# A fused attention kernel: group 1's sums split around group 3's cast, two casts ahead of the weights' split, group 8's sums later, keys 3 and 5 in the outputs' bank

## The diff under test

Five moves, all in the head and the first steps of the loop. On ScalarE, group 1's sums are no longer all behind the cast of group 3: three of the four batches go ahead of it and the last behind it. The casts of groups 4 and 5 go ahead of the scaling and the cast of the query and key weights, and the cast of group 6 ahead of group 3's sums. On VectorE, group 8's sums go from ahead of the centring of key 1 to behind the copy of group 9's second pair of values. The projections of keys 3 and 5 go to `o_bank` instead of `qk_bank`. The waits follow: key 3 waits for the copy of the token weights out of `o_bank`, keys 3, 4 and 5 for the centring of the key before, queries 4 and 6 for one centring fewer, and the first output (`d` = 0) for one more, that of key 5.

```diff
-            return o_bank if s % 2 == 0 and which == KEY else qk_bank
+            return o_bank if which == KEY and (s % 2 == 0 or s in (3, 5)) else qk_bank
...
-            def sums(u):
+            def sums(u, batches=range(GROUP)):
 
-                for b in range(GROUP):
+                for b in batches:
...
-                last.then_inc(xsum_share_ready, 1)
+                if b == GROUP - 1:
+                    last.then_inc(xsum_share_ready, 1)
...
             high_part(1)
             high_part(2)
+            sums(1, range(0, 3))
             high_part(3)
-            sums(1)
+            sums(1, range(3, GROUP))
+            high_part(4)
+            high_part(5)
             act.wait_ge(wqk_loaded, DMA)
             nc.scalar.mul(wqk[:, QUERY, :], wqk[:, QUERY, :], INV_SQRT).then_inc(wq_scaled, 1)
             act.wait_ge(wq_scaled, 1)
             nc.scalar.copy(wqk_hi[:, :, :], wqk[:, :, :]).then_inc(wqk_hi_ready, 1)
-            high_part(4)
-            high_part(5)
+            high_part(6)
             sums(3)
-            high_part(6)
             high_part(7)
...
-                if s == 0:
-                    sums(SPAN)
-                elif exists(s + SPAN + 3):
+                if s > 0 and exists(s + SPAN + 3):
                     sums(s + SPAN + 3)
                 if s in (2, 4):
                     inverse(cb, 0)
                 centre(s + 1, KEY)
                 values(ub, 1)
+                if s == 0:
+                    sums(SPAN)
...
                     if s == 4:
+                        pe.wait_ge(qk_copied, 8)
+                    wait(pe, o_copied, s - 5)
+                elif s in (3, 5) and which == KEY:
+                    if s == 3:
                         pe.wait_ge(unary_copied, 1)
-                    wait(pe, o_copied, s - 5)
+                    pe.wait_ge(qk_copied, 2 * s)
                 elif s < SINGLE or (s, which) == (SINGLE, QUERY):
 
                     before = 2 * s if s % 2 == 0 else 2 * s + which - (which == QUERY)
-                    wait(pe, qk_copied, before - (s == 2))
+                    wait(pe, qk_copied, before - (s in (2, 4, 6)))
...
-                    pe.wait_ge(qk_copied, 2 * (d + 4) + 2)
+                    pe.wait_ge(qk_copied, 2 * (d + 4) + 2 if d > 0 else 12)
```

## The program it belongs to

```python
unary = inputs @ unary_w.T + unary_b
unary_weight = softmax(unary, axis=1).reshape(bs * n_head, -1, 1)
query = (inputs @ wq_w.T + wq_b).reshape(bs * n_head, -1, dph)      # dph = 64, n_head = 2
key   = (inputs @ wk_w.T + wk_b).reshape(bs * n_head, -1, dph)
value = (inputs @ wv_w.T + wv_b).reshape(bs * n_head, -1, dph)
mu_query = query - query.mean(axis=1, keepdims=True)
mu_key   = key - key.mean(axis=1, keepdims=True)
pair_weight = softmax(einsum('bnd,bmd->bnm', mu_query, mu_key) / sqrt(dph), axis=2)
output = ((unary_weight + pair_weight) @ value).reshape(bs, -1, 128)
output = output + inputs @ res_w.T + res_b
```

## Baseline

| what | before |
|---|---|
| time, median of 3 runs | 405.93 us (405.77 to 406.61) |
| the profiled execution's own time | 406.66 us |
| its span on the slowest core | 404.9 us (all cores 403.1 to 404.9) |
| TensorE matmul busy | 394.2 us (97%) |
| VectorE busy | 350.2 us (86%) |
| ScalarE busy | 307.7 us (76%) |
| GpSimd busy | 299.2 us (74%) |
| granted TensorE clock | 1.0 on seven cores of eight, 0.996 at least |
| share of TensorE in the chain that ended last | 84% |

### One profiled run, no edit

How to read it: one execution, slowest core, us unless ns; L and a number is a source line. 1 busy time by engine, 2 the same in 40 slices (tenths; PEclk the granted TensorE clock), 3 DMA queues, 4 the chain that set the end, 5 groups by cost and what they waited for, 6 DMA issues and landing times.

```text
span 404.9 us, 13564 instructions; the slowest of 8 cores (403.1 to 404.9 us)
## 1 busy us (share of the span) xinstructions
PE 394.2 (97%) x4816; PEld 353.4 (87%) x4816; DVE 350.2 (86%) x810; ACT 307.7 (76%) x1407; POOL 299.2 (74%) x580
## 2 busy tenths in 40 slices
PE   8899999999999999999999999999999999999996
PEld 7778878998999899998999989899898989988885
DVE  4989889999899889988999888989989988877785
ACT  3988969776688876867878666977668877598882
POOL 3755798777788777788777779777778777477772
PEclk9999999999999999999999999999999999999999
DMA  7457967878778877777976587886867854566764
GB/s 183 132 113 149 173 148 174 187 168 170 165 198 190 177 166 166 166 192 183 204 150 169 149 198 184 200 157 171 173 166 193 194 123 120 151 159 160 175 177 171
DMA packets 105012, 68.26 MB, mean 169 GB/s; under 512 B 71921, under 2 KB 88562, under 8 KB 104946
## 3 DMA queue, kind: packets, MB, share of 16 engines
q1 hardware_dynamic: 104944, 67.40, 70.6%
q10 hardware_dynamic: 2, 0.00, 0.0%
HBM read 17.04 MB, written 16.78 MB: 84 GB/s over the span
## 4 chain that ended last, share of the span: by engine, by line
PE 84%; ACT 4%; DVE 4%; DMA 4%; POOL 2%; issue 1%; SPq 1%; DVEq 0%; ACTq 0%
PE s_banks L787 8%; PE vru_banks L825 7%; PE t_banks L787 7%; PE o_bank L825 6%; PE qk_bank L742 6%; PE t_banks L806 6%; PE s_banks L806 6%; PE vru_banks L763 5%; PE qk_bank L743 5%; PE qk_bank L744 5%; PE vru_banks L764 5%; PE vru_banks L765 5%; PE s_banks L763 2%; DMA x_in<-x 2%; DVE neg_max L546 2%; PE o_bank L742 2%
## 5 line engine op out<-in xcount | busy, mean ns | idle before, releaser
L341 POOL TENSOR_SCALAR attn<-attn,row_inv,unary 128x128 f32<-128x128 f32 x504 | 217.9, 448 | 82.6 <-DVE row_inv L552 80.7
L408 ACT ACTIVATE attn<-s_banks,neg_max 128x128 f32<-128x128 f32 x256 | 90.1, 378 | 66.1 <-DVE neg_max L546 66.0
L330 POOL TENSOR_TENSOR x_lo<-x_in,x_hi 128x512 fp32r<-128x512 f32 x63 | 79.2, 1277 | 14.3 <-ACT x_hi L384 14.3
L408 ACT ACTIVATE attn<-t_banks,neg_max 128x128 f32<-128x128 f32 x248 | 88.2, 420 | 1.7 <-DVE neg_max L546 1.7
L517 DVE TENSOR_TENSOR qk<-qk_bank,offset 128x512 f32<-128x512 f32 x91 | 61.9, 681 | 11.1 <-PE qk_bank L744 8.3
L533 DVE TENSOR_TENSOR vr<-vru_banks,bvru 128x512 f32<-128x512 f32 x89 | 60.7, 682 | 11.1 <-PE vru_banks L765 10.4
L408 ACT ACTIVATION_READ_ACCUMULATOR attn<-t_banks,neg_max 128x1 f32 x248 | 64.5, 260 | 0.0
L408 ACT ACTIVATION_READ_ACCUMULATOR attn<-s_banks,neg_max 128x1 f32 x256 | 55.4, 217 | 0.0
L763 PE MATMUL vru_banks<-wvru_hi,x_lo 128*128 128x258 f32 x178 | 53.3, 300 | 1.1 <-POOL x_lo L330 0.9
L546 DVE TENSOR_REDUCE neg_max<-s_banks 128x4 f32<-128x512 f32 x64 | 41.2, 686 | 14.5 <-PE s_banks L787 14.5
L764 PE MATMUL vru_banks<-wvru_lo,x_hi 128*128 128x258 f32 x178 | 50.5, 284 | 0.0
(11 more groups left out here) (115 smaller groups left out, 891.6 us busy)
## 6 DMA issues: line engine op xcount, KB each, us to landing
x_in<-x SPq DMA_DIRECT2D x64, 256.0 KB, 5.2
qk<-qk SPq DMA_DIRECT2D x128, 128.0 KB, 3.3
out<-o_sb SPq DMA_DIRECT2D x64, 256.0 KB, 3.6
v<-vr SPq DMA_DIRECT2D x124, 128.0 KB, 4.8
v<-vr SPq DMA_DIRECT2D x8, 64.0 KB, 3.4
o_sb<-w_vru SPq DMA_DIRECT2D x1, 129.0 KB, 2.9
wqk<-w_qk SPq DMA_DIRECT2D x1, 128.0 KB, 6.7
o_sb<-b_vru ACTq DMA_DIRECT2D x1, 1.0 KB
```

Source lines behind the costliest of these rows:

```text
L330: nc.gpsimd.tensor_tensor(x_lo[:, a % SPLIT_RING, :, :], x_in[:, a % X_RING, :, :], x_hi[:, a % SPLIT_RING, :, :].bitcast(F32), ALU.subtra ...
L341: last = nc.gpsimd.tensor_scalar(attn[:, c % ATTN_RING, g, b, :], attn[:, c % ATTN_RING, g, b, :], row_inv[:, c % ROW_RING, g, b:b + 1], u ...
L408: last = nc.scalar.activation(attn[:, c % ATTN_RING, g, b, :], score_banks(c)[:, g * BANK + b * N:g * BANK + (b + 1) * N], ACT.Exp, bias=n ...
```

## Expected

TensorE, busy for 97% of the span, was taken to bound the kernel. The terms 1.2 (head) + 0.55 (group 8's sums) + 0.5 (keys) = 2.25 us led from 405.93 to about 403.7; predicted 403.8 us, between 402.8 and 405.2.

## Timing with the edit

The edit hardly moved the run time (-0.34%).

The kernel after takes 0.9966 of the time before, with a 95% interval of 0.9956 to 0.9977: from 405.93 us this is 1.38 us less, with 0.93 to 1.79 in the interval. Its six undisturbed executions took 404.12 to 405.12 us, and the seven of the kernel before that ran beside them 405.70 to 406.61; two more of after, in which one die ran at a lower clock on two cores, and one of before at 421.23 us are left out.

What follows compares the result with a forecast made beforehand.

Steps and rivals of the forecast that it cites:

- ScalarE's head: Before the loop: sums fill ScalarE's gap, casts 4 and 5 come early; 1.26 us won ahead of the means, 1.2 counted.
- The wait of 0.73 us ahead of group 10's values: At 29.29 us: value banks also wait for VectorE's copy behind group 8's sums; moving these wins about 0.55 of 0.73 us.
- Keys 3 and 5: First loop steps: centring waits (0.20, 0.44 us) and slower first matmuls go, about 0.8 us; 0.5 counted after possible give-back.
- What sets the first means now: Before the loop: VectorE, copying values, is otherwise without a pause up to the means; it can win its 0.99 us only.
- The loss that the prediction feared: Later steps: GpSimd's queue, without a pause from 42.5 to 61 us, absorbs the head's gain; about 406.9 us, slower 0.05.
- late waits for the outputs' bank: Same slower case: key 3's wait for the token weights' copy and the first output's for key 5 end late.

## Review

### Why the prediction was right and where it was wrong

The prediction was 403.8 us, in a range of 402.8 to 405.2, faster with a chance of 0.80. The kernel after is faster, by 1.38 us instead of 2.1, and lies inside the range; one of the three terms of the sum was four times too large. The main cause is the loss of three waits of TensorE in the first steps of the loop: with group 8's sums later and keys 3 and 5 in the outputs' bank, and ScalarE's head left as it was, the kernel took 1.26 us less, 0.9969 (0.9958 to 0.9980) of the time before, the whole change 0.9966 (0.9956 to 0.9977). The distance from the start of the matmuls of the first means to those of the second, the same on all cores within 0.12 us, fell from 31.91 to 30.70 us in both, by 1.21 us, and from there to the eighth means nothing of it was lost (289.30 us before and 289.35 after on core 1).

- The wait of 0.73 us ahead of group 10's values, at 29.29 us. The prediction held that GpSimd, which the row names, was not what ended it, but VectorE's copy behind group 8's sums, and counted 0.55 us. Right: moved alone, the sums cut the wait from 0.73 to 0.25 us and the distance by 0.46, with GpSimd's work untouched.
- Keys 3 and 5. Both waited for the centring of their own query in the bank they shared. The prediction counted 0.8 us for the two waits and the slower first matmuls, and 0.5 of it left where the turn of group 0's weights waits for ScalarE instead. Right in kind, too small in size: alone they cut the distance by 0.79 us and the time by 1.06 (0.53 to 1.62); on core 0 of that kernel key 5 starts 1.05 us earlier, and a quarter of a microsecond of this is given back where group 0's weights are turned. The waits that the profile gives, 0.20 and 0.44 us, undercount what TensorE loses: before key 3, for example, the matmul ahead started at 34.35 us and key 3 at 34.84, 0.49 us behind where the usual step is 0.12.
- ScalarE's head. This is the step that failed: ScalarE "idles 1.74 us for group 3's input", VectorE 0.99 us and TensorE 0.27, "that makes 1.26 us, of which I count 1.2". The mechanism is real, and on the very core that was read, core 1, the first means came 1.59 us earlier, from 21.30 to 19.71. But the term was read on one core, and on that core the input of group 3 landed late. On 27 of the 32 cores of four profiled kernels with ScalarE's old order group 4 was cast by 11.8 us instead of 12.7, VectorE idled 0.35 us at most where core 1 idled 0.99, and over all 32 the median start of the first means was 20.25 us. With the new order it is 19.95. The term is 0.3 us, not 1.2; in the time, the new order alone took 0.41 us off (0.04 to 0.77), and on top of the other two moves 0.12 (1.38 against 1.26), which is within the intervals.
- What sets the first means now. The prediction said VectorE, which copies without a pause. Another 0.6 us of work on VectorE moved them by only 0.34 us and the time not measurably: ScalarE's sums of group 7 end last on most cores (on five of eight the means start 0.23 to 0.25 us after ScalarE leaves these sums), and VectorE has 0.3 us of slack.
- The loss that the prediction feared, in GpSimd's queue from 42.5 us on, did not come, nor did late waits for the outputs' bank, which now ties key 3 to the copy of the token weights and the first output to key 5: the second means stand 1.21 us nearer to the first, as the sum of 0.46 and 0.79 has it within 0.04 us.

With the head at 0.3 us, the keys at 0.79 and the sums at 0.46, the sum is 1.55 us, within the interval of the measured 1.38. The errors were of opposite sign, 0.9 us too much for the head, 0.1 too much for the sums and 0.3 too little for the keys, so the predicted time missed by only 0.8 us (403.8 against 404.6). That it fell inside the range is in part luck: the head's term alone was off by more than the whole time was.

The slowest core sets the time, and it is a different one in each execution. The latest first means were at 21.39 us before and at 21.20 after, 0.19 us apart where the medians are 0.91 apart. In the profile of after the latest core was one whose matmuls ran at half pace, 0.215 us apart instead of 0.12, from ahead of its first input to 10.7 us, and in the kernel with ScalarE's order alone it was again such a core (21.18 us). With three more matmuls ahead of the first input no core ran at that pace between 7.5 and 9.5 us and the latest means started at 20.34 us, but the time rose by 0.93 us over that of before, since two new pauses near the end cost 1.7 to 2.3 us. So it is not shown that the half pace hides a gain of ScalarE's order. A core's end adds its own chance: cores 2 and 3 of the profile of before waited 0.8 and 1.0 us in one place for the crossing of queries and keys by DMA, where their neighbours did not wait.

### What to carry to other kernels

Read a wait in the head on every core before you count it: where it hangs on when an input lands, one core's profile can show four times what the median core can win. Waits that are alike on all eight cores to a tenth of a microsecond, as those in the loop here, reached the time whole, small as they are: 1.21 us in the distance between the means, 1.26 us (0.81 to 1.70) in the time. Where a wait hangs on several semaphores, look at which other engine ended at nearly the same time: the row may name the neighbour, as here, where the two ended 0.01 us apart.

### What the runs showed of the hardware

- TensorE's half pace in the head, and a pause for the first input. Core 6 of the kernel before, behind a pause of 1.93 us, windows with the busy time of TensorE, its granted clock, the DMA share and GB/s:

```profile
7.00:9.00 2.00, 1.86 (x12) 0.74 0.96 274
9.00:11.00 2.00, 2.00 (x11) 0.50 0.90 248
```

The granted clock fell to half (1.2 of 2.4 GHz) in the middle of the work: the steps are 0.12 us up to 7.94 us, then 0.215, and 0.12 again from 11.5. On core 0 of after the matmuls were as slow from 7.05 to 10.7 us, and its rows have 1.00, so the spacing of the matmuls tells more than that column. The trace agrees with the first, and has 0.12 for the second. A pause alone does not bring the half pace: core 6 of after paused 1.18 us and kept the pace of 0.12. In the eight profiles 17 of 64 cores paused over 0.6 us for the first input. Where the two matmuls ahead of the pause had taken 1.07 us, six of seven cores then ran 12 matmuls or more at half pace; where they had taken 0.60 to 1.02 us, one of ten did, and that is core 6 of before.
- With three matmuls more at the start of TensorE's program its trace has two pauses that wait for nothing shown, over 360 us later, at the same two matmuls on all eight cores: 1.0 to 1.5 us of idle time together on each, and 1.7 to 2.3 us by the starts of the rows of matmuls around them. What they are was not tried; that they come with the place of the instructions in the program is a guess.
